# 16-wide heads of three attention stages as fp32 strips of 32 partitions, in one unrolled order of events

**Trace summary.** One profiled execution on the slowest core, in us unless ns is written; L12 is line 12 of the kernel. 1 busy time (PEld: TensorE's weight loads), 2 busy tenths in 40 slices (PEclk: granted clock), 3 DMA queues, 4 the chain that ended last, 5 costly groups with the idle time before them and its releaser, 6 DMA issues. The chain is left out here.

```text
span 5048.6 us, 46004 instructions
## 1 busy us (share of the span) xinstructions
PE 3329.8 (66%) x14557; PEld 1680.7 (33%) x14557; DVE 2402.3 (48%) x3959; ACT 1196.0 (24%) x1599; POOL 1100.7 (22%) x633
## 2 busy tenths in 40 slices
PE   2442657888888888423435599935784687477497
PEld 1222432323233232111123488832221122122386
DVE  2454435555565656576535111135764584476201
ACT  0112112222222222111201122212331144145032
POOL 1100003544454545300010311121445000000112
PEclk7665778989999999655666799967987689689598
DMA  4120110000000000100230344430001400400244
GB/s 101 30 40 0 38 52 16 22 15 21 15 21 23 14 24 0 34 17 26 43 44 25 148 174 174 174 98 23 22 1 40 50 1 5 63 1 1 80 176 148
DMA packets 130792, 252.78 MB, mean 50 GB/s; under 512 B 28731, under 2 KB 91136, under 8 KB 117744
## 3 DMA queue, kind: packets, MB, share of 16 engines
q1 hardware_dynamic: 110320, 128.87, 11.0%
q0 software_dynamic: 20352, 122.43, 6.3%
HBM read 162.74 MB, written 41.16 MB: 40 GB/s over the span
## 5 line engine op out<-in xcount | busy, mean ns | idle before, releaser
L796 POOL TENSOR_TENSOR l1x_added<-l1x_added,l1x_probs 128x1024 f32<-128x1024 f32 x256 | 601.3, 2349 | 528.2 <-ACT l1x_probs L988 482.7
L988 ACT ACTIVATE l1x_probs<-l1x_slots 128x1024 f32<-128x1024 f32 x256 | 262.0, 1024 | 686.7 <-PE l1x_slots L888 686.7
L1054 DVE TENSOR_REDUCE l1x_mx_half<-l1x_ring 128x1 f32<-128x512 f32 x512 | 327.7, 684 | 122.3 <-PE l1x_ring L845 116.6
L516 DVE TENSOR_REDUCE l3a_halves<-l3a_for_max 128x1 f32<-128x512 f32 x512 | 327.6, 686 | 79.8 <-PE l3a_for_max L368 73.1
L454 ACT ACTIVATE l3a_probs<-l3a_scores 128x1024 f32<-128x1024 f32 x256 | 258.7, 1023 | 343.0 <-PE l3a_scores L406 342.8
L900 PE MATMUL l1x_pv<-l1x_probs,l1x_V 128*64 128x512 f32 x1152 | 324.2, 642 | 5.1 <-ACT l1x_probs L986 5.1
L882 PE MATMUL l1x_slots<-l1x_Q,l1x_K 64*128 64x512 f32 x1152 | 326.8, 646 | 0.0
L368 PE MATMUL l3a_for_max<-l3a_KS,l3a_QS 128*128 128x512 bf16 x512 | 231.0, 457 | 84.0 <-DVE l3a_halves L516 48.2
L2085 DVE TENSOR_TENSOR l2f_hh<-l2f_sg,l2f_hid 128x256 f32<-128x256 f32 x184 | 77.4, 421 | 294.9 <-ACT l2f_sg L1983 294.9
L1938 PE MATMUL l2f_hid<-l2f_xgT,l2f_gate 128*128 128x256 f32 x736 | 190.8, 382 | 1.1 <-ACT l2f_xgT L1972 1.1
L1938 PE MATMUL l2f_hid<-l2f_xgT,l2f_up 128*128 128x256 f32 x736 | 189.8, 380 | 0.0
(11 more groups left out here) (567 smaller groups left out, 5593.3 us busy)
## 6 DMA issues: line engine op xcount, KB each, us to landing
l1x_lT<-l1x_lT_all SPq DMA_DIRECT2D x15, 1024.0 KB, 4.6
l0x_QS<-l0x_parts SPq DMA_DIRECT2D x24, 256.0 KB, 8.7
l1x_w<-in_l_qkv SPq DMA_DIRECT2D x16, 384.0 KB, 3.1
l2x_QS<-l2x_parts SPq DMA_DIRECT2D x24, 256.0 KB, 8.7
l3a_QS<-l3a_parts SPq DMA_DIRECT2D x24, 256.0 KB, 8.7
l3a_KS<-l3a_parts SPq DMA_DIRECT2D x24, 256.0 KB, 16.5
slots_in<-zeros POOLq DMA_DIRECT2D x1, 5888.0 KB, 25.2
l2f_xg<-slots_in SPq DMA_DIRECT2D x23, 256.0 KB, 3.3
```

Of the source, the lines that this page charges most:

```text
L516: ins = nc.vector.tensor_reduce(halves[:, i % 2, i // 2:i // 2 + 1], for_max[:, i % 2, :], AX.X, ALU.max)
L796: ins = nc.gpsimd.tensor_tensor(added[h][:], added[h][:], p, ALU.add)
L988: ins = nc.scalar.activation(p, s2[m % 2], ACT.Exp)
L1054: ins = nc.vector.tensor_reduce(mx_half[:, h, col:col + 1], bank, AX.X, ALU.max)
```

**Timings so far.**

| what | value |
|---|---|
| time, median of 3 (lowest to highest) | 5053.91 us (5049.01 to 5063.26) |
| profiled execution, its time and its span | 5050.27 us, 5048.6 us |
| busy: PE, DVE, ACT, POOL | 66%, 48%, 24%, 22% of the span |
| mean granted TensorE clock | 0.796 of full speed |
| l0x: first statistics to begin of the last residual add | 45.6 to 354.5 us |
| l2x: the same | 2404.4 to 2713.0 us |
| l3a: the same | 3879.7 to 4696.1 us |
| one reduction to maxima in l2x, 128 x 4 x 77 | 473 ns, 64 in the stage |
| l0x waits of VectorE for its x, two batches | 36.2 us |

**Reference program.**

```
# l0x and l2x (with biases; l0x also has a mask over the 77 keys), then x + tanh(gate) * out
# l3a (no biases), then x + out
q, k, v = split_heads(norm(x) @ Wq), split_heads(src @ Wk), split_heads(src @ Wv)   # 16 heads x 16
p = softmax(q @ k.T / 4)
out = merge_heads(p @ v) @ Wo
```

**Modification.** The bf16 parts, the 96 gathered rows and the transfers that place them are gone. Weights of Q and K are padded so that each head takes 32 partitions: 16 values, one row for the negated maximum, and three for the mask. A quad of four heads fills 128 partitions, Q and K stay fp32 in place, and GpSimd makes a rounded bf16 copy of each (`Qb`, `Kb`). Scores are fp32 products of 32 rows by `tile_position=(32 * j, 0)`; maxima come from the bf16 copies, two heads at a time, into a ring of three PSUM banks. Maxima are transposed on TensorE and subtracted from Q by VectorE (`turn`). Both batches are one unrolled list of events (`plan16`): 16 units of one quad and 512 queries, the maxima one unit ahead (l3a) or two (l0x, l2x), and projections, V and output products put between as jobs. Scores are issued in two halves, each when its PSUM slot is free. The division takes the reciprocal of the sums alone, between two transposes of 32 x 32 blocks on VectorE. ScalarE copies the projections, `pv` and the output product out of PSUM. The load of x is issued before the weights, and the store of each half batch goes out by itself.

```diff
-Q_TERMS = (0, 1, 2, 0, 1, 0)
-K_TERMS = (0, 0, 0, 1, 1, 2)
-TERM_ROWS = 16 * len(Q_TERMS)
...
+def plan16(n_kt, cross):
+
+    units, look = 16, 2 if cross else 1
+    paces = (2,) if cross else (2, 3, 3, 2, 2, 2, 2, 0)
...
+    def maxima(u, steps):
+        nonlocal ring
+        for k in steps:
+            events.append(("max", ring, u, k))
+            ring += 2
+
+    def turn(u):
+        nonlocal ring
+        events.append(("turn", ring, u))
+        ring += 1
...
+        if not cross:
+            job("v", 0, 1)
+        maxima(u, steps[8:])
+        turn(u)
+    last = None
+    for u in range(units):
+        done = 0
+        for i in range(n_kt):
+            events.append(("scores", slot, u, i))
+            slot += 2
+            if (u, i) == (norm_at, 0):
+                events.append(("norm", 1))
+            ahead = u + look < units
+            if ahead:
+                maxima(u + look, range(done, done + paces[i]))
+                done += paces[i]
+            if last is not None:
+                events.append(("values", slot - 4, *last))
+                if last[1] == n_kt - 1:
+                    events.append(("divide", last[0]))
+            last = (u, i)
+            if ahead and i == n_kt - 1:
+                turn(u + look)
+            for kind, b, k in jobs.get((u, i), ()):
+                job(kind, b, k)
+    events.append(("values", slot - 2, *last))
+    events.append(("divide", last[0]))
+    job("wo", 1, 1)
+    return fix_slots(events)
...
+            def low_terms(kind, m, b, q):
+                pool.wait_ge(s["slot_done"], m + 1)
+                src, dst = (Q, Qb) if kind == "q" else (K, Kb)
+                pool.tensor_copy(dst[:, q, :], src[:, q, :]).then_inc(s["low_ready"], 1)
...
+            def free_slot(m, n=1):
+
+                if m + n > 2:
+                    pe.wait_ge(s["slot_done"], m + n - 2)
+
+            def free_banks(r, n):
+
+                if r + n > RING:
+                    pe.wait_ge(s["ring_done"], r + n - RING)
...
+            def maxima(r, u, k):
+
+                b, q, h = parts_of(u)
+                free_banks(r, 2)
+                if k == 0:
+                    pe.wait_ge(s["low_ready"], max(low_at["q", b, q], low_at["kc" if cross else ("k", b, q)]))
+                for t in (range(4) if cross else [k // 4]):
+                    at = h * CH + t * P
+                    for e in range(2):
+                        j = 2 * (k % 2 if cross else k // 2 % 2) + e
+                        rows = slice(32 * j, 32 * j + 32)
+                        bank = ring[:, (r + e) % RING, :]
+                        out, keys = (bank[:, t * P:t * P + SC], slice(b * SC, b * SC + SC)) if cross else (bank, slice(k % 2 * CH, k % 2 * CH + CH))
+                        last = nc.tensor.matmul(out, Qb[rows, q, at:at + P], Kb[rows, q, keys], start=True, stop=True, tile_position=(32 * j, 0))
+                last.then_inc(s["max_psum"], 1)
+
+            def turn(r, u):
+                free_banks(r, 1)
+                pe.wait_ge(s["mx_ready"], u + 1)
+                for t in range(4):
+                    last = nc.tensor.transpose(ring[:, r % RING, t * P:(t + 1) * P], W[:, u % W_BUFS, t, :], c.ident[:])
+                last.then_inc(s["turned_psum"], 1)
+
+            def scores(m, u, i):
+
+                b, q, h = parts_of(u)
+                if i == 0:
+                    pe.wait_ge(s["shifted"], u + 1)
+                    pe.wait_ge(s["slot_done"], done_at["kc",] if cross else done_at["k", b, q])
+                at = b * SC if cross else i * P
+                for j in range(4):
+                    if j % 2 == 0:
+                        free_slot(m + j // 2)
+                    rows = slice(32 * j, 32 * j + 32)
+                    last = nc.tensor.matmul(slot_ps[0:kw, (m + j // 2) % 2 * 2 + j % 2, :], K[rows, q, at:at + kw], Q[rows, q, h * CH:(h + 1) * CH],
+                                            start=True, stop=True, tile_position=(32 * j, 0))
+                    if j % 2 == 1:
+                        last.then_inc(s["slot_ready"], 1)
+
+            def values(m, u, i):
+                b, q, h = parts_of(u)
+                n = u * n_kt + i
+                pe.wait_ge(s["slot_done"], m + 2)
+                if i == 0 and u > 0:
+                    pe.wait_ge(s["raw_ready"], u)
+                if i == 0:
+                    pe.wait_ge(s["slot_done"], done_at["vc",] if cross else done_at["v", b, 1])
+                for j in range(4):
+                    col = 32 * (4 * q + j)
+                    last = nc.tensor.matmul(pv[32 * j:32 * j + 32, :], V[0:kw, b, i, col:col + 32], probs[0:kw, n % PROBS, j // 2, j % 2 * CH:j % 2 * CH + CH],
+                                            start=i == 0, stop=i == n_kt - 1, tile_position=(0, 32 * j))
+                last.then_inc(s["pv_done"], 1)
...
+            def weights(m, u, i):
+                n = u * n_kt + i
+                if n >= PROBS:
+                    act.wait_ge(s["pv_done"], n - PROBS + 1)
+                for pair in range(2):
+                    act.wait_ge(s["slot_ready"], m + pair + 1)
+                    nc.scalar.activation(probs[0:kw, n % PROBS, pair, :], s2[(m + pair) % 2][0:kw, :], ACT.Exp).then_inc(s["slot_done"], 1)
+
+            def keep_sums(u):
+                act.wait_ge(s["pv_done"], (u + 1) * n_kt)
+                if u >= 2:
+                    act.wait_ge(s["ot_ready"], u - 1)
+                nc.scalar.activation(raw[u % 2][:], pv[:], ACT.Copy).then_inc(s["raw_ready"], 1)
...
+            def maxima(r, u, k, seen):
+
+                dve.wait_ge(s["max_psum"], seen)
+                for e in range(2):
+                    bank = ring[:, (r + e) % RING, :]
                     if cross:
+                        j = 2 * (k % 2) + e
+                        ins = nc.vector.tensor_reduce(W[:, u % W_BUFS, :, 32 * j + 16:32 * j + 17], bank.rearrange("p (t n) -> p t n", t=4)[:, :, 0:SC],
                                                       AX.X, ALU.max)
                     else:
+                        col = k // 4 * 4 + 2 * (k // 2 % 2) + e
+                        ins = nc.vector.tensor_reduce(halves[:, k % 2, col:col + 1], bank, AX.X, ALU.max)
+                    ins.then_inc(s["ring_done"], 1)
...
+            def turn(r, u):
+                b, q, h = parts_of(u)
+                dve.wait_ge(s["ring_done"], r)
+                if cross:
+                    dve.sem_inc(s["mx_ready"], 1)
                 else:
+                    nc.vector.tensor_tensor(W[:, u % W_BUFS, :, :].rearrange("p t (j d) -> p t j d", d=32)[:, :, :, 16],
+                                            halves[:, 0, :].rearrange("p (t j) -> p t j", j=4),
+                                            halves[:, 1, :].rearrange("p (t j) -> p t j", j=4), ALU.max).then_inc(s["mx_ready"], 1)
+                dve.wait_ge(s["turned_psum"], u + 1)
+                dve.wait_ge(s["slot_done"], done_at["q", b, q])
+                at = slice(h * CH, (h + 1) * CH)
+                nc.vector.scalar_tensor_tensor(Q[:, q, at], ring[:, r % RING, :], -1.0, Q[:, q, at], ALU.mult, ALU.add).then_inc(s["shifted"], 1)
+                dve.wait_ge(s["shifted"], u + 1)
+                dve.sem_inc(s["ring_done"], 1)
+
+            def divide(u):
+                b, q, h = parts_of(u)
+                dve.wait_ge(s["raw_ready"], u + 1)
+                if b:
+                    dve.wait_ge(s["slot_done"], done_at["wo", 0, h])
+                r = raw[u % 2]
+                div.add(nc.vector.transpose(turned[:], r[:]))
+                div.wait()
+                div.add(nc.vector.reciprocal(inv[:], turned[:].rearrange("p (c r) -> p c r", r=32)[:, :, 16]))
+                div.wait()
+                div.add(nc.vector.transpose(rsum[:], inv[:].unsqueeze(2).broadcast_to([P, CH // 32, 32])))
+                div.wait()
+                nc.vector.tensor_tensor(OT[:, q, h * CH:(h + 1) * CH], r[:], rsum[:], ALU.mult).then_inc(s["ot_ready"], 1)
...
+    def padded(m):
+        out = np.zeros((m.shape[0], 16, 32), np.float32)
+        out[:, :, 0:16] = m.reshape(m.shape[0], 16, 16)
+        return out.reshape(m.shape[0], 2 * D)
...
+    bias[0][:, 17:20] = 4.0 * np.array(FAR_PARTS, np.float32)
+    bias[1][:, 16] = 1.0
```

More of the change, by code:

```diff
@@ L181, in attention16, with fix_slots @@
+def fix_slots(events):
+    at = {(e[2], e[3]): e[1] for e in events if e[0] == "scores"}
+    return [(e[0], at[e[2], e[3]], e[2], e[3]) if e[0] == "values" else e for e in events]
 def attention16(nc, c, name, x_in, x_out, w, gate, ctx_t=None, mask=None, ln=None, twice=False, slots=None):
-    H, QUADS = 16, 4
+    QUADS, RING, PROBS = 4, 3, 3
     cross = ctx_t is not None
-    nk = SC if cross else S
+    nk = B * SC if cross else S
     n_kt = 1 if cross else NT
-    kw = nk if cross else P
@@ L225, in attention16 @@
[L225 to L233, removed]
+        slot_ps = ctx.enter_context(nc.psum_tensor(f"{name}_slot", [P, 4, 512], F32))
```

(131 more changed lines are left out.)

464 lines of the change are left out of this document (183 added, 281 removed).

**Effect.** Run time went down by 4.5%.

The kernel after takes 4826.49 us (median of 4 runs, 4820.85 to 4829.42) against 5052.08 us before: a ratio of 0.9548, 95% interval 0.9531 to 0.9566. That is about 226 us less; forecast were 4,510 us, 545 us less.

What follows compares the result with a forecast made beforehand. VectorE was taken to bound the new l3a, and chains of hand-overs the cross units. Savings of 260 us in l3a, 150 us in l0x and 135 us in l2x sum to 545 us, giving 4,510 us, range 4,390 to 4,650 us.

Steps and rivals of the forecast that it cites:

- the transfers go: All three attention stages: the bf16 splits and the gathers by DMA disappear; no separate size given.
- x comes earlier: l0x: its late load of x was counted in its about 340 us; l0x was to save 150 us in all.
- the reciprocal shrinks: l3a: reciprocals over 128x512, 53.6 us, shrink to a few elements.
- the serial start and drain of the second batch go: Attention stages, two batches in series: the second batch's serial start and drain disappear; no separate size given.
- TensorE's three matmuls per head pair fit under VectorE: l3a: with strips of rows side by side, TensorE's work fits under VectorE's; cited 512 matmuls of 423 ns in 109 us.
- the 32 us a unit: l3a: time for each of 15 units of four heads and 512 queries, set by VectorE.
- the 570 us of l3a: l3a: 15 units of 32 us plus about 90 us for start, first maxima and end; 260 us less.
- an estimated 6.5 us in which the ring runs dry: l3a, per unit: time in which TensorE is busy with scores or values and VectorE gets no maxima.
- the bf16 strips that the forecast pointed to: l1x's 64-row strips running side by side, 512 of 423 ns in 109 us, cited as the model for l3a's matmuls.
- 285 us from l0x and l2x: Cross-attention stages: saving of 150 us in l0x and 135 us in l2x, each taking 190 to 205 us after.
- a chain of hand-overs of about 9 us: l0x and l2x: length of one cross unit; sixteen with start and end make 190 to 205 us.
- The rival named in the forecast: l3a: strips run one after another or TensorE's clock drops; units over 60 us, about 5,080 us; chance of slower 0.03.

**Why the direction was right and the size was not.**

**The main cause of the 226 us.** It is the transfers that placed bf16 parts and negated maxima in the score operands, and the waits for them. The kernel before without these transfers (its score operands then hold constants, and TensorE waits for VectorE's maxima themselves), otherwise as it was, took 4878.4 us, 176 us less than with them. l0x and l2x each got 56 to 58 us shorter, TensorE's 61 us of waits for transfers in l2x shrinking to 3 us; l3a got 59 us shorter. Of the rest, 35 us is the earlier load of x in l0x, whose statistics start at 10.4 instead of 45.6 us. The last 15 us are not isolated.

**Right: the transfers go, x comes earlier, the reciprocal shrinks.** The reciprocals of l3a went from 53.6 to 4.1 us. With the dropped splits (20 us) and the copies out of PSUM that ScalarE now makes (32 us) that is most of the 111 us by which VectorE's work in l3a fell (505 to 394 us busy), but VectorE only waits longer now: 268 us for maxima, against 73 us.

**Wrong: "the serial start and drain of the second batch go".** They moved; they didn't go. With the second batch started behind the first again, and all else kept, the kernel took 4827.4 us against 4826.5 us. Putting projections between the groups of another batch hides them only if the engine that does them has time there. TensorE doesn't have it: it is busy for 600 of the 778 us of l3a, and VectorE waits 268 us for its maxima. Two units of l3a that hold such projections took 54.2 and 50.9 us; with the batches behind one another and no projections in them, 40.8 and 38.1 us.

**The steps that failed: "TensorE's three matmuls per head pair fit under VectorE", and with it the 32 us a unit and the 570 us of l3a.** The forecast let VectorE set the stage: 22 us of reductions per unit of four heads and 512 queries, 3.5 us for shift and division, an estimated 6.5 us in which the ring runs dry, 32 us for each of 15 units, and 90 us around them. l3a took 777.6 us. Its 15 steps from one shift of Q to the next (3755.6 to 4432.2 us) average 45.1 us, with 101 us around them. VectorE's own work was sized about right, 23.4 us a step. Two terms were not:

- The ring runs dry for longer than 6.5 us. The six units with nothing but their own attention take 37.7 us on average; in one of 38.0 us VectorE works for 23.3 us and waits for 14.1 us. Against 32 us that is 85 us over 15 units.
- Projections, transposes and output products inside the units had no term. The nine units that hold them take 50.1 us, 12.4 us more, which is 111 us.

With the 11 us around the units these are the 208 us by which l3a missed 570 us.

TensorE's three matmuls do not fit under VectorE: maxima, scores and values keep it busy for 116, 210 and 176 us, against 321 us of reductions. At the price of the bf16 strips that the forecast pointed to (109 us for 512 instructions) three of them would be 327 us. But the scores and values are fp32, and an fp32 product is two instructions in the trace. l3a's values already showed 1024 instructions for 512 products before the change, and 139 us of busy time are therefore 1.09 us for four strips (139.3 by 128 groups); taken for 1024 products, they would be half of that. The forecast doesn't say which price it used. The new fp32 scores are of the same kind (210 us, against 163 us as bf16 before), and the padding of each head to 32 columns doubles the projections of Q and K (35 us before, 70 us after).

Nor did the forecast ask what the pipeline of before took: in the groups read at the full clock, four heads and 128 keys took 3.14 us there, and the new one takes 3.45 us. l3a gained only what the transfers had cost: without them the old order takes 759.5 us, 18 us less than the new one.

The Trainium skill, on the page "FP8 and Floating Point Precision", section "TensorE Precision Notes", says that a true fp32 product takes four passes through the array. The trace agrees only that an fp32 product is more than one pass: two instructions each, and eight of them for four strips of scores in 1.14 us, where two bf16 strips of the same length take 0.38 us. That there are four passes it doesn't show.

**How the longer wait comes about.** TensorE and VectorE take turns. The ring has three banks and a step of maxima takes two, so the second of two steps waits for a reduction (0.79 us in the group read, 143 us in the stage), and VectorE then runs dry while TensorE does values and scores. With one of the steps moved behind the values, the same work took 4703.9 us, 123 us less; with bf16 scores and values, which shorten the burst, 4685.8 us; with reductions of 32 columns, which leave out most keys and shorten VectorE's side, 4697.1 us. All three bring l3a to 638 to 658 us and the units with nothing else to 29 to 31 us, the forecast's 32 us or less. With the moved step and bf16 together l3a took 637.0 us, as with bf16 alone, so the loss is one, some 120 to 140 us. What holds the stage at 637 us is the other term: the nine units with projections, transposes and output products still take 12 us more than the others, 108 us in all. That the projections are the price is shown for two units, by the run that took them out; for the rest it is read from which units are long.

**Wrong by size: the cross stages.** Forecast were 285 us from l0x and l2x, measured 169 us. The sum took a unit as a chain of hand-overs of about 9 us, for which it had no row. In both stages a unit took 11.4 us, 35 us more in 15 steps; l2x as a whole took 238.3 us instead of 190 to 205 us. TensorE's busy time in l2x rose from 140 to 168 us. With the turn moved ahead of the division, which takes one hand-over out of the chain, a unit of l2x took 10.4 us, and l0x took 242.0 and l2x 226.3 us, 8 and 12 us less: that hand-over is a part of the miss. What the rest of a unit's excess consists of stays open; no run removed work from these stages.

**Wrong in the adding up.** The forecast's own rows give less than 545 us. l2x took 311 us, from which 190 to 205 us leave 106 to 121 us and not 135; l3a took 818 us, from which 570 us leave 248 us and not 260. With these the sum is about 505 us, so some 40 of the 319 us of the miss were lost before any row of the new kernel.

**The rival named in the forecast.** Strips did run side by side (eight instructions of scores in 1.14 us), so that half of it was wrong. The other half, a lower clock that keeps VectorE waiting, was partly there: l3a was granted 0.81 of the full clock, as before the change, and the units took 45 us, short of that rival's 60 us and more.

**What to carry to other kernels.**

Count TensorE's instructions per product in the rows before costing a product: a count twice the calls means that the mean is half a product. Before pricing a rewritten pipeline, read the period of the old one from the timeline, at the same clock, and compare like with like; here the old one was the faster in the groups read, and the gain came from the transfers around it. And before counting work as hidden because it moves between other work, check that the engine that does it is not the one that others wait for, and give that work a term in the sum: here it was 12 us in each of nine units.

**What the hardware showed that was not expected.**

With l3a's scores and values as bf16 the granted clock of the stage fell from 0.81 to 0.63 of 2.4 GHz, a mean of stretches at that level and at 1.2 GHz, with TensorE busy for 430 of 638 us instead of 600 of 778; so 193 us of halved products became 170 us of busy time. With one step of maxima moved it rose to 0.88 and the same instructions took 552 instead of 600 us. Here a change of order or type was thus paid or charged a second time by the clock.

The six transfers of a stack in l2x were issued in 3.9 us, and TensorE waited up to 14.8 us at once for transfers of a stack; the waits for transfers came to 61 us in a stage of 311 us, at a DMA share of 0.26.
